# A three-stage language-model tower on one core: folded key weights, negated logits and value scaling on GpSimd in the second attention

## The edit

Six things change, nearly all in the second attention.

- The product of the key and query weights is formed once, on TensorE and ScalarE, behind the first attention (`fold_pe`, `fold_act`). A batch then projects only one 128x256 block, `k_s`, and takes the logits against the turned tokens themselves. A term for each key, which comes out of one more column of the value projection, is carried to the maximum.
- The logits are negated: the mask is positive, the maximum is a minimum, and the exponential has scale -1. The mask is one matmul of 256 columns and goes first.
- The scaling of the values by the sums moves from VectorE to GpSimd.
- The second norm is written straight to `x13`; the copy on GpSimd goes.
- The output's last bias row is added to `res2` by four accumulating DMAs instead of GpSimd in each batch.
- Six splits of `tv2` leave the loop's tail and stand behind it, four of them behind the issue of the first four DMAs; the merge waits for each split by itself. The biases no longer wait for one merge step.

```diff
-MASKED = -1.0e30
+MASKED = 1.0e30
...
-    "attn": (("aWq", 128), ("aWk", 128), ("aWv", 128), ("abq", 1), ("abk", 1)),
+    "attn": (("aWqT", 128), ("aWkT", 128), ("aWv", 128), ("abq", 1), ("abk", 1)),
...
-        BEFORE_BIASES = 1
+        BEFORE_BIASES = 0
 
...
+        k_s = qk_s[:, :, 1, :]
+
+        def nT_of(b):
+            return (nT[:, b % 2, :], qk_s[:, b % 2, 0, :])[b // 2 % 2]
 
...
+            sp.wait_ge(bparts_dve, 2)
+            sp.dma_start(lnb_dram, lng[0:8, 1, :]).then_inc(lnb_written, 16)
             sp.wait_ge(biases_ready, 2)
...
+            pe.wait_ge(ld_attn, 16 * 2)
+            pe.wait_ge(qk_copied, NB)
+            pe.matmul(bank[0][:, 0:D], awkT, awqT, start=True, stop=True)
+            pe.matmul(bank[0][:, D:D + 1], awqT, abk, start=True, stop=True)
+            pe.matmul(bank[0][:, D + 1:D + 2], awkT, abq, start=True, stop=True)
+            pe.matmul(bank[0][:, D + 2:D + 3], abq.to_broadcast([P, P]), abk, start=True, stop=True)\
+                .then_inc(fold_pe, 1)
...
-                    mm = pe.transpose(t_b[:, T + k * P:T + (k + 1) * P], x13_s[:, u, k * P:(k + 1) * P], ident)
+                    mm = pe.transpose(t_b[:, T + k * P:T + (k + 1) * P], x13[:, b, k * P:(k + 1) * P], ident)
...
             def project(b, u):
                 after(pe, nT_ready, b + 1)
-                after(pe, qk2_copied, b)
+                after(pe, k_copied, b)
+                pe.matmul(qk_b[:, 0:T], awqT, nT_of(b), start=True, stop=True).then_inc(k_projected, 1)
                 after(pe, v_copied, b)
                 for k in range(2):
-                    pe.matmul(qk_b[:, k * T:(k + 1) * T], aw[:, k, :], nT[:, u, :], start=True, stop=True)
-                for k in range(2):
-                    mm = pe.matmul(v_b[:, k * P:(k + 1) * P], nT[:, u, k * P:(k + 1) * P], aw[:, 2, :],
+                    mm = pe.matmul(v_b[:, k * (D + 1):(k + 1) * (D + 1)], nT_of(b)[:, k * P:(k + 1) * P], awvx,
                                    start=True, stop=True)
-                mm.then_inc(qkv_ready, 1)
+                mm.then_inc(v_projected, 1)
 
             def logits(b, u):
-                after(pe, qk2_copied, b + 1)
                 after(pe, cprobs_ready, b)
-                pe.matmul(l_b[:, 0:T], qk_s[:, u, 1, 0:P], qk_s[:, u, 0, :], start=True, stop=False,
+                pe.matmul(l_b[:, 0:T], ident_b[:], maskT[:].rearrange("p k t -> p (k t)"), start=True, stop=False,
                           skip_group_check=True)
-                pe.matmul(l_b[:, T:T + P], qk_s[:, u, 1, P:T], qk_s[:, u, 0, P:T],
-                          start=False, stop=False, skip_group_check=True)
-                pe.matmul(l_b[:, 0:P], ident_b[:], maskT[:], start=False, stop=False,
+                after(pe, k_copied, b + 1)
+                pe.matmul(l_b[:, P:P + T], k_s[:, u, 0:P], nT_of(b), start=False, stop=False,
                           skip_group_check=True)
-                pe.matmul(l_b[:, T:T + P], ident_b[:], maskT[:], start=False, stop=True,
-                          skip_group_check=True).then_inc(logits_ready, 1)
+                pe.matmul(l_b[:, 0:P], k_s[:, u, P:T], nT_of(b)[:, P:T],
+                          start=False, stop=True, skip_group_check=True).then_inc(logits_ready, 1)
 
...
+                    if f == 0:
+                        pe.wait_ge(tv2_split, dc + 1)
...
+            act.wait_ge(fold_pe, 1)
+            act.activation(awqT, bank[0][:, 0:D], ACT.Copy, scale=-1.0).then_inc(fold_act, 1)
+            act.activation(abk, bank[0][:, D:D + 1], ACT.Copy, scale=-1.0).then_inc(fold_act, 1)
+            act.activation(abq, bank[0][:, D + 1:D + 2], ACT.Copy).then_inc(fold_act, 1)
+            for k in range(2):
+                act.activation(abv[:, k * (D + 1) + D:(k + 1) * (D + 1)], bank[0][:, D + 2:D + 3], ACT.Copy)\
+                    .then_inc(fold_act, 1)
 
...
-                after(act, qkv_ready, b - 1)
-                act.activation(nT[:, u, :], t_b[:, 0:T], ACT.Copy).then_inc(nT_ready, 1)
-
-            def bias_qk(b, u):
-                after(act, qkv_ready, b + 1)
+                after(act, logits_ready, b - 3)
+                act.activation(nT_of(b), t_b[:, 0:T], ACT.Copy).then_inc(nT_ready, 1)
+
+            def bias_k(b, u):
+                after(act, k_projected, b + 1)
                 after(act, logits_ready, b - 1)
-                for k in range(2):
-                    ins = act.activation(qk_s[:, u, k, :], qk_b[:, k * T:(k + 1) * T], ACT.Identity,
-                                         bias=acol[:, k:k + 1])
-                ins.then_inc(qk2_copied, 1)
+                act.activation(k_s[:, u, :], qk_b[:, 0:T], ACT.Identity, bias=abk).then_inc(k_copied, 1)
 
             def exponentials_c(b, u):
                 after(act, ncmax_ready, b + 1)
                 after(act, read_ready, b - 1)
                 pr = prob[:, u].rearrange("p k t -> p (k t)")
-                act.activation(pr[:, 0:T], l_b[:, 0:T], ACT.Exp, bias=nmax[:, u, 0:1],
+                act.activation(pr[:, 0:T], l_b[:, P:P + T], ACT.Exp, bias=nmax[:, u, 0:1], scale=-1.0,
                                accum_out=psums[:, u, 0:1])
-                act.activation(pr[:, T:T + P], l_b[:, T:T + P], ACT.Exp, bias=nmax[:, u, 1:2],
+                act.activation(pr[:, T:T + P], l_b[:, 0:P], ACT.Exp, bias=nmax[:, u, 1:2], scale=-1.0,
                                accum_out=psums[:, u, 1:2]).then_inc(cprobs_ready, 1)
 
...
             def shift_h(b, u):
                 after(dve, rstd1_ready, b + 1)
                 after(dve, n_ready, b - 1)
-                for k in range(2):
-                    ins = dve.tensor_scalar(nm1[:, u, k:k + 1], mv1[:, u, k, 0:1], rs1[:, u, k:k + 1], -1.0,
-                                            mult, mult)
-                ins.then_inc(shift1_ready, 1)
+                dve.scalar_tensor_tensor(nm1[:, u, :], mv1[:, u, :, 0], -1.0, rs1[:, u, :],
+                                         mult, mult).then_inc(shift1_ready, 1)
 
...
             def column_max(b, u):
                 after(dve, logits_ready, b + 1)
                 after(dve, ncmax_ready, b - 1)
-                dve.tensor_reduce(rmax[:, u, 0:1], l_b[:, 0:T], AX.X, ALU.max)
-                dve.tensor_reduce(rmax[:, u, 1:2], l_b[:, T:T + P], AX.X, ALU.max).then_inc(cmax_ready, 1)
+                dve.tensor_reduce(rmax[:, u, 0:1], l_b[:, P:P + T], AX.X, ALU.min)
+                dve.tensor_reduce(rmax[:, u, 1:2], l_b[:, 0:P], AX.X, ALU.min).then_inc(cmax_ready, 1)
 
             def negate_max(b, u):
                 after(dve, cmax_ready, b + 1)
                 after(dve, cprobs_ready, b - 1)
-                dve.tensor_scalar(nmax[:, u, :], rmax[:, u, :], -1.0, None, mult).then_inc(ncmax_ready, 1)
+                after(dve, v_copied, b + 1)
+                for k in range(2):
+                    row = v_s[:, u, k, D:D + 1]
+                    ins = dve.tensor_scalar(nmax[:, u, k:k + 1], rmax[:, u, k:k + 1], row, row, sub, add)
+                ins.then_inc(ncmax_ready, 1)
 
...
-            def scale_v(b, u):
-                after(dve, csum_ready, b + 1)
-                after(dve, v_copied, b + 1)
-                after(dve, read_ready, b - 1)
-                for k in range(2):
-                    ins = dve.tensor_scalar(vp_s[:, u, k * P:(k + 1) * P], v_s[:, u, k * P:(k + 1) * P],
-                                            rsum[:, u, k:k + 1], INV_SQRT_K, mult, mult)
-                ins.then_inc(vp_ready, 1)
-
...
             def norm_m(b, u):
                 after(dve, rstd2_ready, b + 1)
-                after(dve, m_turned, b - 1)
-                after(dve, m_kept, b - 1)
-                for k in range(2):
-                    ins = dve.tensor_scalar(x13_s[:, u, k * P:(k + 1) * P], res2[:, b, k * P:(k + 1) * P],
+                for k in range(2):
+                    ins = dve.tensor_scalar(x13[:, b, k * P:(k + 1) * P], res2[:, b, k * P:(k + 1) * P],
...
-                dve.wait_ge(hlb_ready, b + 1)
...
+                dve.wait_ge(hlb_added[b // 4], 16)
...
 
             split_tv2(0)
             split_tv2(1)
-            pool.wait_ge(bparts_dve, 2)
             root(1)
 
-            def split_more(i):
-                if NB <= i < NB + 6:
-                    split_tv2(2 + i - NB)
+            def scale_v(b, u):
+                after(pool, csum_ready, b + 1)
+                after(pool, v_copied, b + 1)
+                after(pool, read_ready, b - 1)
+                for k in range(2):
+                    ins = pool.tensor_scalar(vp_s[:, u, k * P:(k + 1) * P], v_s[:, u, k, 0:D],
+                                             rsum[:, u, k:k + 1], INV_SQRT_K, ALU.mult, ALU.mult)
+                ins.then_inc(vp_ready, 1)
...
-            twice = lambda t: t.rearrange("p (k d) -> p k d", k=2)
-
-            def add_bias_row(b, u):
-                after(pool, m_ready, b + 1)
-                pool.tensor_tensor(twice(res2[:, b, :]), twice(res2[:, b, :]),
```

(85 more changed lines are left out.)

## What the kernel has to compute

```python
def _layernorm(x, axis=-1, eps=1e-05): ...
def tower(x):                                   # x: (16, 256) token numbers below 128, D = 128
    h = tok(x)          # embedding, attention, norm over the whole tensor, feed-forward 128-512-128, norm again
    h = h + attn(_layernorm(h))
    h = h + ffn(_layernorm(h))
    return h

def attn(n):                                    # the second attention
    keys, queries, values = n @ Wk + bk, n @ Wq + bq, n @ Wv + bv
    logits = einsum('btk,bsk->bts', queries, keys)
    logits = where(triu(ones((t, t)), k=1), -inf, logits)
    probs = softmax(logits, axis=1) / sqrt(128)  # over the queries t, for each key s
    return n + einsum('bts,bsv->btv', probs, values)

def ffn(m):                                     # weights merged for each batch
    g = (relu(m @ gfc1_w.T + gfc1_b) @ gfc2_w.T + gfc2_b).mean(axis=1)
    W1m, b1m = W1 + einsum('be,efd->bfd', g, tv_W1), b1 + g @ tv_b1
    W2m, b2m = W2 + einsum('be,edf->bdf', g, tv_W2), b2 + g @ tv_b2
    out = relu(einsum('bsd,bfd->bsf', m, W1m) + b1m) @ W2m + b2m
    return layernorm(m + out) * lng + lnb       # lng, lnb: (128,) rows merged from the tasks
```

## Where the time went without the edit

| | |
|---|---|
| median of three runs | 298.28 us |
| the profiled execution: time, span | 299.39 us, 297.6 us |
| PE, PEld busy | 267.0 us (90%), 239.3 us (80%) |
| DVE (VectorE) busy | 238.6 us (80%) |
| ACT (ScalarE) busy | 162.8 us (55%) |
| POOL (GpSimd) busy | 158.5 us (53%) |
| DMA issued by POOL | 4 of 512 KB, 9.3 us from issue to landing |
| mean granted clock of PE | 0.956 |

### One profiled run, no edit

How to read it: one execution, slowest core, us unless ns; L and a number is a source line. 1 busy time by engine, 2 the same in 40 slices (tenths; PEclk the granted TensorE clock), 3 DMA queues, 4 the chain that set the end, 5 groups by cost and what they waited for, 6 DMA issues and landing times. The chain is left out here.

```text
span 297.6 us, 5983 instructions
## 1 busy us (share of the span) xinstructions
PE 267.0 (90%) x1784; PEld 239.3 (80%) x1784; DVE 238.6 (80%) x735; ACT 162.8 (55%) x451; POOL 158.5 (53%) x228
## 2 busy tenths in 40 slices
PE   5999999979999996279999999787899999999990
PEld 4899999967777784167889888677799999999990
DVE  2898888967568767356999999996769839999985
ACT  2155555762646537357789996652300487776640
POOL 2432236114766746232456676766522586888862
PEclk9999999997999999559999999997999999999998
DMA  7994000000000000000000000000019401111111
GB/s 201 391 424 193 2 1 0 3 0 2 0 0 1 2 2 0 0 0 2 1 2 2 0 4 0 3 1 0 2 10 178 99 2 35 38 36 39 36 55 54
DMA packets 7200, 13.56 MB, mean 46 GB/s; under 512 B 600, under 2 KB 5368, under 8 KB 6784
## 3 DMA queue, kind: packets, MB, share of 16 engines
q1 hardware_dynamic: 6592, 11.08, 10.6%
q0 software_dynamic: 576, 2.10, 4.0%
HBM read 11.06 MB, written 2.11 MB: 44 GB/s over the span
## 5 line engine op out<-in xcount | busy, mean ns | idle before, releaser
L852 ACT ACTIVATE z_all<-bank,b1m 128x256 f32<-128x256 f32 x64 | 25.1, 476 | 17.5 <-PE bank L709 17.5
L1194 POOL TENSOR_SCALAR onehot<-z_all,res 128x256 fp32r<-128x256 int32 x16 | 14.8, 927 | 32.8 <-PE bank L472 27.8
L721 PE MATMUL bank<-w2m,z_all 128*128 128x128 f32 x256 | 31.0, 275 | 0.0
L721 PEld LDWEIGHTS bank<-w2m,z_all 128*128 128x128 f32 x256 | 29.9, 192 | 0.0
L1233 POOL TENSOR_TENSOR hid_lo<-hid_act,hid_hi 128x512 fp32r<-128x512 f32 x16 | 20.7, 1298 | 16.2 <-ACT hid_hi L776 14.8
L1178 DVE SCALAR_TENSOR_TENSOR prob<-qk_s,rs,res 128x128 f32<-128x128 f32 x32 | 25.3, 829 | 1.1 <-DVE qk_s L1169 0.7
L1295 POOL TENSOR_TENSOR x_lo<-w1m,x_hi 128x512 fp32r<-128x512 f32 x16 | 21.0, 1310 | 0.0
L750 ACT ACTIVATE probT<-bank 128x512 f32<-128x512 f32 x16 | 9.6, 597 | 19.4 <-PE bank L490 19.4
L988 DVE TENSOR_SCALAR hid_hi<-bank,nbvec 128x512 fp32r<-128x512 f32 x16 | 12.0, 748 | 10.1 <-PE bank L552 9.7
L707 PE MATMUL bank<-w_hi,x_hi 128*128 128x256 f32 x64 | 19.4, 304 | 0.3 <-POOL x_lo L1295 0.2
L776 ACT ACTIVATE hid_hi<-hid_act 128x512 fp32r<-128x512 f32 x16 | 10.1, 632 | 16.0 <-PE bank L552 15.9
(11 more groups left out here) (227 smaller groups left out, 934.2 us busy)
## 6 DMA issues: line engine op xcount, KB each, us to landing
tv<-in_tv_W SPq DMA_DIRECT2D x2, 2048.0 KB, 16.9
x<-b_rows POOLq DMA_DIRECT2D x4, 512.0 KB, 9.3
out<-prob SPq DMA_DIRECT2D x16, 128.0 KB, 1.8
z_all<-in_x SPq DMA_DIRECT2D x1, 1024.0 KB, 8.9
later_in<-in_later SPq DMA_DIRECT2D x1, 647.0 KB
z_all<-in_x SPq DMA_DIRECT2D x2, 256.0 KB, 4.8
z_all<-in_x SPq DMA_DIRECT2D x1, 512.0 KB, 6.9
res<-in_ffn SPq DMA_DIRECT2D x1, 512.0 KB, 9.8
```

Source lines behind the costliest of these rows:

```text
L721: mm = pe.matmul(o_b[u][:, k * P:(k + 1) * P], hid2[:, u, f, k * P:(k + 1) * P], w2m[:, b, f, :], start=(f == 0), stop=(f == FCH - 1))
L852: act.activation(hid2[:, u, f, :], bank[2 * u + f // 2][:, f % 2 * T:(f % 2 + 1) * T], ACT.Relu, bias=b1m[:, f, b:b + 1]).then_inc(relu2_a ...
```

## Timing with the edit

Run time went down by 2.7%.

The kernel after takes 290.01 us (median of four runs, 289.95 to 290.17) against 298.31 us for the kernel before: a ratio of 0.9733, 95% interval 0.9701 to 0.9765. The profiled execution has a span of 288.1 us, against 297.6 us, 9.5 us less; by the medians it is 8.3 us, as the profiled execution of the kernel before was 1.1 us above its median (299.39 us).

The account below looks back on a forecast made before the run. The prediction took VectorE to bound the second attention's batches: 298.3 us less 8.5 for the batches and 2.5 for the splits, plus 1.0 for the fold and DMAs, gives 288.3 us, between 282 and 294.5.

Parts of the forecast that it names:

- 8.5 us for the loop's batches: Second attention: a batch 0.5 to 0.6 us shorter over 16 batches, with some of 0.7 us lost to waits on GpSimd.
- VectorE as the limit of the loop: Second attention, 160 to 180 us: VectorE busy 19.86 of 20 us, with a batch taking 4.1 us.
- 0.7 us a batch for the two value scalings: Second attention, VectorE: two scalings of 491 ns each leave every batch, counted as 0.7 us because they overlap with neighbours.
- The shift and the negated maximum: Second attention, VectorE: one small shift leaves each batch, and the second instruction of the negated maximum takes that back.
- The forecast batch: Second attention: a batch expected at about 3.55 us, from 4.1 us before.
- Moving the splits out of the tail, 2.5 us: End of second attention: splits moved behind the loop give back some 0.5 us on each of the last five batches.
- TensorE and ScalarE don't take over: Second attention: TensorE loses the query projection and one mask matmul, ScalarE one 477 ns copy, so neither becomes the limit.
- The mask matmul: Second attention, TensorE: one mask matmul leaves each batch, part of why TensorE would not become the limit.
- The price of 1.0 us: Cost added to the sum: about 0.5 us for the fold and about 0.5 us for the second set of DMAs.
- The fold, expected to cost 0.5 us: Ahead of the first feed-forward stage: forming the key and query weight product adds about 0.5 us.
- The second set of DMAs: Feed of the last stage: four more accumulating DMAs delay GpSimd's first split there by about 0.5 us.

## Review

### Why the prediction was right, and where its sum was not

The forecast was 288.3 us (282 to 294.5) and faster; the kernel takes 290.01 us against 298.31 us.

**The main cause.** In the second attention two engines stood close to each other in every batch, and the change shortened both; and at the stage's end VectorE was blocked by long GpSimd instructions, which it no longer is. (A batch is the distance between two of VectorE's column maxima.) In the kernel before VectorE set 4.13 us a batch: with one projection and one ScalarE copy fewer it stayed at 4.13 us, though TensorE then had 1.3 us of gaps in 20 us. With the rest of the change in place but a second projection and copy put back, TensorE set 4.06 us and the whole kernel took 294.1 us (0.9838 of the kernel before, against 0.9733 for the kernel after). Only with VectorE's value scaling and the projection both gone is it 3.77 us. The largest single piece is at the end of the stage: the last four batches took 4.70 us each and take 3.69 us, 4.0 us together. There the scalings on VectorE met GpSimd's 128x512 splits (they prepare the task weights) and the bias row in front of each: a pair took 1.02 to 1.98 us instead of 0.46, and the two slowest stood beside both. Put back into the kernel after, neither the scaling on VectorE alone (291.2 us) nor the splits in the tail of GpSimd's loop alone (288.4 us) brings this back: the last batches stay at 3.7 us. Both together give 4.32 us a batch and 293.3 us. The 0.38 us left to 4.70 fits the bias row, which no run put back.

**The sum came near partly by luck.** It took off 8.5 us for the loop's batches and 2.5 us for the splits and added 1.0 us. Of the 9.5 us between the two profiled executions, the loop's shorter batch gave about 4.5 (3.1 us over 11 distances, and 0.36 us on each of the last four), the end of the stage 2.6 more, and 2.6 us came ahead of the first column maximum, which the sum didn't have; the price was not paid. The loop fell short by 4 us; the start and the unpaid price made up for 3.6 us of it.

**VectorE as the limit of the loop: right.** The forecast took it from VectorE's 19.86 busy us of 20. The trace alone did not prove it, as TensorE stood at 20.00; the kernel before with one projection less, at 4.13 us a batch, did.

**0.7 us a batch for the two value scalings: the term that failed.** It was worked out from a mean of 491 ns over 150 to 205 us. That mean mixes 271 ns (145 to 179 us) with 749 ns (179 to 203 us, mostly beside GpSimd's bias row and splits). In the loop a pair holds VectorE for 0.38 us, from its start to the next instruction's. And it stood between the row statistics and their aggregation, which waits for them: without it the statistics hold VectorE for 0.57 us instead of 0.40, so 0.17 us comes back as a wait. That leaves 0.21 us, and the kernel with the scaling alone back on VectorE shows the same: 3.97 us a batch against 3.77. The shift and the negated maximum did cancel, 0.17 us less and 0.19 us more. Another 0.16 us came from the second norm, whose pair holds VectorE for 0.51 us instead of 0.67 now that GpSimd's bias row isn't beside it. The kernel before shows that the row did it: its first two norms, which have no row beside them, take 0.60 and 0.59 us and hold VectorE for 0.51 us, the seven behind them, each with a row beside its first half, 0.75 to 0.76 us and 0.67 to 0.68:

```profile
152.07 0.59 DVE L1097 TENSOR_SCALAR x_s<-res,mv,rs 128x128 f32<-128x128 f32 x2
...
168.44 0.75 DVE L1097 TENSOR_SCALAR x_s<-res,mv,rs 128x128 f32<-128x128 f32 x2
```

```profile
168.12 0.73 POOL L1272 TENSOR_TENSOR res<-res,lng 128x256 f32<-128x256 f32 x1
```

The forecast batch was 3.55 us; it is 3.77 us, a gain of 0.36 us instead of 0.5 to 0.6. Over the first 11 distances it came to 3.1 us.

**Moving the splits out of the tail, 2.5 us: near in size, wrong in cause.** The last four batches gained about 1.0 us each, 0.65 us more than those of the loop, 2.6 us in all. But it was taken for GpSimd being late with its small operations. With the splits put back in the tail and the scaling left on GpSimd the distances stayed at 3.69 us and the ratio to the kernel before was even lower, 0.9626 against 0.9733. So the move itself was worth nothing here. What was slow was VectorE's scaling beside them. The SBUF page of the Trainium skill (SBUF — State Buffer, section "Who interferes with whom") says that VectorE in a two-port mode, which `tensor_scalar` can enter, and GpSimd hold one pair of ports exclusively for a whole instruction; the trace agrees: the column maximum behind the pair of 1.98 us starts at 184.51 us, as the split begun at 183.23 ends. By that rule the move also had a price, and the runs show it: two of the splits met the last second norm, a pair took 2.26 us instead of 0.59, and with them held back until it was written the way from the last column maximum to the last stage was 0.9 us shorter.

**TensorE and ScalarE don't take over: right**, at 3.77 us. But the margin came from the fold; with the second projection TensorE takes over at 4.06 us. The mask matmul that the forecast also took off was worth nothing: two matmuls of 128 columns, from 166.29 to 166.41 us, became one of 256, from 164.94 to 165.05.

**The price of 1.0 us: there was none.** The fold, expected to cost 0.5 us, fits into gaps ahead of the first feed-forward, whose first matmul of 512 columns starts at 69.20 us against 69.22; the second attention's first matmul starts at 122.03 us against 122.20. The second set of DMAs, expected to delay GpSimd's first split of the last stage by 0.5 us, was issued while TensorE still merged weights; the last stage takes 61.82 us against 61.65.

**Not in the prediction: 2.6 us up to the first column maximum.** Of these, 2.4 us lie between the stage's first matmul and that maximum, 10.7 us instead of 13.2. In both the clock is granted at 0.50, the 1.2 GHz level, from 118 us on; before it is back at full rate between 134 and 136 us, after between 130 and 132 us. Part of this is the missing projection: left out of the kernel before it makes the stretch 1.0 us shorter, put back into the kernel after 0.6 us longer. Part is the clock of this one execution: three variants of the kernel after with the same code up to there took 11.8 us, with full rate back between 132 and 136 us. What brings the clock back earlier or later was not tested.

**Nothing gained between the last maximum and the last stage** (37.93 us against 37.88). The tail's shorter waits were spent: 0.9 us on the norm beside the splits, and from 206 to 210 us, in the middle of the merge, the granted clock was 0.64 and 0.51 (before, such a dip fell between 202 and 208 us, partly into waits of TensorE). In the profiled execution with the second projection put back no dip fell there, and the same way took 36.3 us. The kernel after, TensorE busy throughout:

```profile
206.00:208.00 2.00, 2.00 (x12) 2.00 (x12) 1.39 (x5) 0.00 (x0) 0.00 (x0) 0.64 0.07 16
208.00:210.00 2.00, 2.00 (x12) 2.00 (x11) 0.99 (x2) 0.00 (x0) 0.00 (x0) 0.51 0.01 1
210.00:212.00 2.00, 2.00 (x20) 2.00 (x20) 1.23 (x3) 0.00 (x0) 1.86 (x3) 1.00 0.10 12
```

It does 12 matmuls in 2 us at 0.51 and 20 at full clock.

### What to carry to other kernels

Before a mean of one instruction goes into a sum, cut its stretch in two: 491 ns was 271 ns in the loop and 749 ns at the end, and the difference was a second mechanism, counted twice. Where two engines are both busy for nearly 20 of 20 us, take work from both or expect nothing in the loop: one projection less left the batch at 4.13 us. Look at what stands on VectorE before a long GpSimd instruction over SBUF is moved: beside one, a pair of 128x128 fp32 `tensor_scalar` from SBUF to SBUF was blocked, and moving the splits only moved the collision to the next such pair (0.59 to 2.26 us). And undo each part of a change by itself: here the kernel with the splits back in their old place was the fastest measured (288.4 us).

### What the runs showed of the hardware

- A pair of 128x128 fp32 `tensor_scalar` on VectorE, SBUF to SBUF, takes 0.46 us alone, up to 1.57 us beside one GpSimd `tensor_tensor` of 128x512 (1.27 us), and 1.94 to 2.26 us beside two GpSimd instructions in a row.
- Not only `tensor_scalar` is held up: a VectorE `tensor_tensor` of 128x128 with both inputs in SBUF took 0.53 us beside a GpSimd copy of 0.40 us and 0.29 us without one. Column maxima and row statistics beside a split took 0.42 and 0.47 us, as they do elsewhere.
- The same scaling takes 374 ns on GpSimd and 271 ns on VectorE, and GpSimd, which lost its bias row and copy in exchange, stayed at 13.2 busy us of 20 (13.8 before).
- A busy TensorE of 20.00 in 20 us, with 138 matmuls, was not the limit: with 131 matmuls in the same stretch the batch stayed at 4.13 us.
- Eight accumulating DMAs from GpSimd's queue instead of four left the last stage's time within 0.2 us (61.82 against 61.65).
